# Softmax attention: VectorE's side blocks at other steps of the attention loop

## The diff under test

The side tasks `C`, `E`, `t`, `s`, `W`, `P`, `N`, `B` and `O` stand at other steps of the list. `C0` and `E0` are run for the batch one behind (-1) at the end of the list rather than for the one two behind at its start; `t0` is one step later than `P0` and `h0`; `W0`, `W1` and `P1` to `P3` stand one to a step. The inverse root's chain has one instruction less: the integer conversion is the output of the multiplication.

```diff
-    SIDE = {0: ("o3", "g3", "v0", "C0"), 1: ("a0", "C1"), 2: ("d0", "v1", "C2"), 3: ("a1", "C3"), 4: ("H0", "n0"), 5: ("P0", "h0", "t0"),
-            6: ("q0", "s0", "W0", "W1"), 7: ("Q0", "P1", "P2"), 8: ("q1", "P3"), 9: ("u0", "Q1"), 10: ("k0",), 11: ("r0", "K0"),
-            12: ("k1", "g0"), 13: ("K1",), 14: ("y0", "S0"), 15: ("w0", "S1"), 16: ("y1", "p0", "S2"), 17: ("w1", "S3"),
-            18: ("O0", "p1", "S4"), 19: ("B0", "S5"), 20: ("O1", "N0", "g1"), 21: ("B1",), 22: ("N1",), 23: ("N2",), 24: ("X0",),
-            25: ("T0", "x0"), 26: ("Z0", "X1"), 27: ("z0", "g2"), 28: ("T1", "x1"), 29: ("Z1",), 30: ("z1",), 31: ("E0",)}
-    BATCH = {"o": -1, "g3": -1, "d": -1, ...
+    SIDE = {0: ("o3", "g3", "v0", "C1"), 1: ("a0", "C2"), 2: ("d0", "v1", "C3"), 3: ("a1",),
+            4: ("H0", "n0"), 5: ("P0", "h0"), 6: ("q0", "t0"), 7: ("s0", "Q0", "W0"), 8: ("q1", "W1"), 9: ("u0", "Q1", "P1"),
+            10: ("k0", "P2"), 11: ("r0", "K0", "P3"), 12: ("k1", "g0"), 13: ("K1",), 14: ("y0", "S0"), 15: ("w0", "S1"),
+            16: ("y1", "p0", "S2"), 17: ("w1", "S3"), 18: ("O0", "p1", "S4"), 19: ("N0", "S5"), 20: ("B0", "g1"), 21: ("O1", "N1"),
+            22: ("B1",), 23: ("N2",), 24: ("X0",), 25: ("T0", "x0"), 26: ("Z0", "X1"), 27: ("z0", "g2"), 28: ("T1", "x1"), 29: ("Z1",),
+            30: ("z1", "E0"), 31: ("C0",)}
+    BATCH = {"o": -1, "C0": -1, "g3": -1, "d": -1, ...
...
-            FRONT, BACK = 14, 14
+            FRONT, BACK = 13, 14
...
-                    fc.step(v.tensor_scalar(it[:, :], it[:, :], -0.5, float(0x5f3759df), ALU.mult, ALU.add))
-                    fc.step(v.tensor_copy(ri[:, :], it[:, :]))
+                    fc.step(v.tensor_scalar(ri[:, :], it[:, :], -0.5, float(0x5f3759df), ALU.mult, ALU.add))
...
                 elif j == 1:
+                    bc.base, bc.n = BACK * r, 1
                     dve.wait_ge(S["s_done"], r + 1)
```

More of the change, by code:

```diff
@@ L1045, in softmax_attention @@
     PIECES = ("q0", "Q0", "k0", "K0", "q1", "Q1", "k1", "K1")
-    SIDE = {0: ("o3", "g3", "v0", "C0"), 1: ("a0", "C1"), 2: ("d0", "v1", "C2"), 3: ("a1", "C3"), 4: ("H0", "n0"), 5: ("P0", "h0", "t0"),
[4 rows of a table removed]
-    BATCH = {"o": -1, "g3": -1, "d": -1, "t": -1, "s": -1, "u": -1, "r": -1, "y": -1, "w": -1, "p": -1, "N": -1, "X": -1, "T": -1, "x": -1,
+    SIDE = {0: ("o3", "g3", "v0", "C1"), 1: ("a0", "C2"), 2: ("d0", "v1", "C3"), 3: ("a1",),
[5 rows of a table added]
+    BATCH = {"o": -1, "C0": -1, "g3": -1, "d": -1, "t": -1, "s": -1, "u": -1, "r": -1, "y": -1, "w": -1, "p": -1, "N": -1, "X": -1, "T": -1, "x": -1,
              "Z": -1, "z": -1, "E": -1, "C": -2, "H": -2, "h": -2, "P": -2, "W": -2, "S": -2, "O": -2, "B": -2,
              "g": 0, "v": 1, "a": 1, "n": 2, "q": 2, "k": 2, "Q": 2, "K": 2}
-    ENDING = ("-1 o3", "-1 g3", "-2 C0", "-2 C1", "-1 d0", "-2 C2", "-2 C3", "-2 H0", "-2 P0", "-2 h0", "-1 t0", "-1 s0", "-2 W0", "-2 W1",
+    ENDING = ("-1 o3", "-1 g3", "-2 C1", "-1 d0", "-2 C2", "-2 C3", "-2 H0", "-2 P0", "-2 h0", "-1 t0", "-1 s0", "-2 W0", "-2 W1",
               "-2 P1", "-2 P2", "-2 P3", "-1 u0", "-2 O0", "-2 B0", "-2 O1", "-2 B1", "-1 r0", "-2 S0", "-2 S1", "-2 S2", "-2 S3", "-2 S4",
               "-2 S5", "-1 y0", "-1 w0", "-1 p0", "-1 y1", "-1 w1", "-1 p1", "-1 N0", "-1 N1", "-1 N2", "-1 X0", "-1 T0", "-1 x0", "-1 Z0",
[1 row of a table removed]
-    LAST = ("C0", "C1", "C2", "C3", "H0", "h0", "P0", "W0", "W1", "P1", "P2", "P3", "S0", "S1", "S2", "O0", "B0", "S3", "S4", "S5", "O1", "B1")
[1 row of a table added]
+    LAST = ("C1", "C2", "C3", "H0", "W0", "W1", "P0", "h0", "P1", "P2", "P3", "S0", "S1", "S2", "O0", "B0", "S3", "S4", "S5", "O1", "B1")
     RING = 1
```

## What the kernel has to compute

```python
# x: (16, 256, 512); attention over 16 heads of 16 features, 512 queries and 512 keys a batch
scores = jnp.einsum('bhqd,bhkd->bhqk', q, k) * scale
attn = jax.nn.softmax(scores, axis=-1)
out = jnp.einsum('bhqk,bhkd->bhqd', attn, v)
out = jnp.einsum('bsf,of->bso', out, Wo) + bo
x = x + out
# router and shared expert, on layernorm(x), 4096 tokens of 512
su = x_flat @ w_shared_up
shared = jax.nn.silu(g_s) * y_s @ w_shared_down
scores = jax.nn.sigmoid(x_flat @ w_gate)          # 64 experts
_, topk_idx = jax.lax.top_k(scores, 6)
w = w / w.sum(-1, keepdims=True)
pos = cumsum of one_hot(topk_idx), per expert      # slot of a token, 256 slots each
x_disp = x_flat[token_ids] scattered to (expert, pos)
```

## Baseline

| | us |
|---|---|
| time, median of 3 runs | 2746.53 |
| the profiled execution's own time | 2753.53 |
| its span | 2751.8 |
| PE busy | 2317.9 (84%) |
| DVE busy | 1810.2 (66%) |
| ACT busy | 1195.9 (43%) |
| POOL busy | 1245.5 (45%) |
| DVE, row maxima (L1403), 1024 instructions | 650.0 busy, 338.8 idle before them |
| PE, score tiles for the maxima (L1698), 1024 instructions | 405.8 busy, 87.9 idle before them |

### Its profile

The page is one execution under the profiler, slowest core; times in us unless marked ns, Lnnn a source line. Parts: engine busy times, 40 slices in busy tenths (PEclk is TensorE's granted clock), DMA queues, the critical chain, the costliest instruction groups (busy, mean ns, idle before and its releaser), DMA issues. The chain is left out here.

```text
span 2751.8 us, 39023 instructions
## 1 busy us (share of the span) xinstructions
PE 2317.9 (84%) x10629; PEld 1089.3 (40%) x10664; DVE 1810.2 (66%) x4052; ACT 1195.9 (43%) x1683; POOL 1245.5 (45%) x1754
## 2 busy tenths in 40 slices
PE   5899896588888859999999999999999994789981
PEld 5666665244444412233332333333332221455551
DVE  7899998666666557577766666776676743344441
ACT  4332433344444414565555555555555571223330
POOL 2777772244444342334444544334455334455552
PEclk9999998799999978999999999999999996899996
DMA  6433525795000055556654654555456311899997
GB/s 247 134 99 103 160 95 197 216 302 191 0 0 0 0 107 102 106 99 157 152 149 145 168 122 129 144 135 129 112 127 118 76 57 47 230 279 284 286 263 143
DMA packets 255891, 386.00 MB, mean 140 GB/s; under 512 B 36707, under 2 KB 144739, under 8 KB 253712
## 3 DMA queue, kind: packets, MB, share of 16 engines
q1 hardware_dynamic: 205520, 276.78, 38.1%
q0 software_dynamic: 50240, 107.80, 16.1%
HBM read 215.49 MB, written 202.10 MB: 152 GB/s over the span
## 5 line engine op out<-in xcount | busy, mean ns | idle before, releaser
L1403 DVE TENSOR_REDUCE att_mx<-att_pm 128x1 f32<-128x512 f32 x1024 | 650.0, 683 | 338.8 <-PE att_pm L1698 324.1
L1565 ACT ACTIVATE att_pT<-att_pex 128x1024 f32<-128x1024 f32 x512 | 524.4, 1027 | 490.0 <-PE att_pex L1730 490.0
L1698 PE MATMUL att_pm<-att_ks,att_qs 96*128 96x512 bf16 x1024 | 405.8, 397 | 87.9 <-DVE att_mx L1403 60.2
L1730 PE MATMUL att_pex<-att_qs,att_ks 99*128 99x512 bf16 x1024 | 385.2, 383 | 2.6 <-DMA att_qs<-att_mrow 1.3
L448 PE MATMUL ssm_y<-arena 128*128 128x288 f32 x1280 | 325.5, 412 | 37.7 <-POOL arena L390 10.0
L448 PEld LDWEIGHTS ssm_y<-arena 128*128 128x128 f32 x1280 | 240.8, 191 | 122.2 <-POOL arena L391 21.6
L1432 POOL TENSOR_TENSOR att_pad<-att_zero 128x1 f32<-128x1 f32 x128 | 25.1, 196 | 574.1 <-ACT att_on L1515 368.8
L1714 PE MATMUL att_pav<-att_pT,att_va 128*32 128x512 f32 x2048 | 277.7, 615 | 3.4 <-ACT att_pT L1565 1.7
L1698 PEld LDWEIGHTS att_pm<-att_ks,att_qs 96*128 96x128 bf16 x1024 | 99.3, 97 | 433.5 <-DVE att_mx L1403 367.3
L1489 POOL DMA_INDIRECT slot_rows<-att_xr,att_target x192 | 188.7, 983 | 63.2 <-issue 63.2
L891 ACT ACTIVATE ffn_th<-ffn_pg,ffn_cc 128x512 f32<-128x512 f32 x128 | 87.9, 687 | 245.5 <-PE ffn_pv L947 245.5
(11 more groups left out here) (255 smaller groups left out, 3826.2 us busy)
## 6 DMA issues: line engine op xcount, KB each, us to landing
slot_rows<-ffn_blank SPq DMA_DIRECT2D x8, 4616.0 KB, 46.2
moe_xg<-slot_rows SPq DMA_DIRECT2D x64, 577.0 KB, 10.9
qk_parts<-att_prt SPq DMA_DIRECT2D x64, 384.0 KB, 2.5
att_qs<-qk_parts SPq DMA_DIRECT2D x192, 128.0 KB, 4.5
att_ks<-qk_parts SPq DMA_DIRECT2D x192, 128.0 KB, 7.4
ssm_wf<-in_L_ffn_w_gv SPq DMA_DIRECT2D x16, 1024.0 KB, 7.2
weighted<-att_on POOLq DMA_DIRECT2D x64, 256.0 KB, 2.7
moe_wu<-in_L_ffn_w_up SPq DMA_DIRECT2D x64, 256.0 KB, 6.3
```

The lines of the kernel that those rows point to most:

```text
L1403: nc.vector.tensor_reduce(mx[:, c:c + 1], pm[c % 2][:, :], AX.X, ALU.max).then_inc(S["mx_out"], 1)
L1565: nc.scalar.activation(pT[:, u % 2, 2 * pair:2 * pair + 2, :], pex[pair][:, :, :], ACT.Exp, scale=SCALE).then_inc(S["ex_out"], 1)
L1698: nc.tensor.matmul(pm[c % 2][:, :], qs[0:KS, s, j, q * P:(q + 1) * P], ks[0:KS, s, j, :], start=True, stop=True).then_inc(S["mx_mm"], 1)
L1730: mm = nc.tensor.matmul(pex[pair][:, k, :], ks[0:KS + PARTS, s, head, (u % 4) * P:(u % 4 + 1) * P], qs[0:KS + PARTS, s, head, :], start=Tr ...
```

## Measured

The edit saved 1.0% of the run time.

The changed kernel takes 2722.75 us (median) against 2747.15 us before; the ratio is 0.9899, 95% interval 0.9866 to 0.9932. One of the five executions after took 5220.62 us, at a granted clock of 1.0; this slow run counts in the median and not in the ratio, and no trace shows its cause. The profiled execution spans 2721.0 us, 30.8 less than the one before. Most of this lies in the attention loop. From the first batch's maxima being negated (1051.33 us into the span before, 1050.72 after) to the last batch's (2221.42 and 2193.79), the loop is 27.0 us shorter; from there to the end it is 530.38 us against 527.21.

What follows compares the result with a forecast made beforehand. TensorE was taken to bound the attention loop. 2.2 us a batch over 14 batches, about 30 us, plus 4 us for the clock, less about 5 us given back, makes some 29 us: 2717 us, between 2694 and 2740.

Steps and rivals of the forecast that it cites:

- TensorE bounds the loop: Attention loop: only TensorE's waits for VectorE and their after-costs can be won, 3.7 us in one batch of about 75.9 us.
- The 1.41 us wait at step 7: TensorE's largest wait for VectorE in the batch, at step 7; taken as wholly gone, 1.41 us.
- 0.6 us at step 22: TensorE's 1.07 us wait at step 22, half of it N1; 0.6 us counted as won.
- 0.2 us for smaller waits: Smaller TensorE waits in the batch, together 0.2 us won.
- 2.2 us of waits a batch: Sum of TensorE waits won per batch; about 30 us over the 14 batches that carry the full list.
- 4 us for the clock: Projection matmuls behind the step 7 wait, 3.10 us for 1.98; if in every second batch and half goes, 4 us won.
- 5 us given back: Loss of about 5 us from new small waits and 0.2 us of C0 behind the maxima's chain.
- the way to slower: C0 at step 31 stalls TensorE about 1.2 us, 14 times, step 7 wait only moves: 2763 us; chance of slower 0.04.

## Looking back

### Why the prediction was right, and where its terms were off

The main cause: the small blocks around steps 5 to 8 (the denominators' reciprocal, the router's weights and slots) no longer stand together in front of reductions that TensorE's next score tiles need. This takes away two waits of TensorE, up to 0.78 us at step 6 (in five of eleven batches) and 1.42 us at step 7 (in eight), and the stretch at half clock that followed them in four. With these blocks moved alone the kernel took 2731.62 us against 2765.53 (ratio 0.9893, where the whole change has 0.9899); with them alone put back, everything else as changed, it took 2770.28, and the gain was gone.

The forecast was 2717 us and a gain of about 29 us; the kernel took 2722.75, 24.4 less than before, inside the range of 2694 to 2740. That the sum came so close is in part luck: waits that it had not named made up for a new one that it had priced too low. Point by point:

- TensorE bounds the loop and only its waits, and what they cost afterwards, can be won: right. Per nine batches the loop lost 16.7 us of TensorE standing still and 4.2 us of TensorE working slowly, while VectorE's busy time rose by 20.7 us, most of it at no cost.
- The 1.41 us wait at step 7 goes: right. The two weight blocks in one step make it: with only weights and slots spread out it was gone in all eleven batches, though the reciprocal still stood in front, and with only the reciprocal moved eight batches kept one of 1.36 to 2.15 us. A late reciprocal lengthens it: in two batches of the kernel before, where VectorE stood under 1 us for the denominators, it was 0.56 and 0.66 us. "I take this wait as gone" missed what the blocks meet in their new places. The weights' second block now runs while GpSimd subtracts, and its copy takes 1.08 us for 0.17 and its scaling 1.32 for 0.41; TensorE waits 0.66 us at step 9 instead. So 0.75 us of that term was won on balance, not 1.41.
- 0.6 us at step 22: right as a size. 0.17 and 1.07 us became one wait of 0.59. Timed alone, the moves there gave a ratio of 0.9974 with an interval up to 1.0006, so their gain is seen in the trace but not shown in time.
- 0.2 us for smaller waits: too little. The 0.52 us wait at step 5 went as well, because the router's first blocks come a step earlier. These moves were not timed alone. With all changed but the reciprocal, the weights and the slots, this wait was gone and yet no time was won: TensorE's wait at step 6 was then up to 2.02 us, against at most 0.78 before. VectorE stood 27.0 us for the denominators' DMA over nine batches there, against 17.9; less than half of the difference is VectorE's coming sooner, the rest is a DMA that landed later, and why it did is not shown.
- 2.2 us of waits a batch: it was 2.0 (34.5 to 16.5 us over nine batches). The loss at GpSimd was made up by the gain at step 5 and by a wait of up to 0.78 us at step 6, which five of eleven batches had and the one that the prediction read had not.
- 4 us for the clock, "half of it goes": too little. Over eleven batches TensorE is busy 6.9 us less (813.5 us before, 806.6 after): four of them had a stretch at the lower clock before and none after, and such a batch has TensorE busy 1.4 to 2.9 us longer. How much this is worth varies from run to run: the kernel before alone ran between 2744.04 us at a mean granted clock of 0.953 and 2784.17 at 0.944. Moving the reciprocal alone (ratio 0.9941) or the weights and slots alone (0.9949) shortened the waits by only 1.4 and 1.5 us over nine batches; how much of the rest is the clock is not shown, since at a mean of 0.949 the first took 2746.84 us and the kernel before 2764.18 and 2764.67.
- 5 us given back by new small waits and the sigmoid block behind the maxima: too little in the first and too much in the second. The 0.66 us at step 9 alone makes some 9 us over 14 batches (an estimate). The sigmoid block at step 31, which was also the way to slower, cost nothing: the wait there was 0.57 us before and is 0.57 us after, because the reductions behind the block, done at 1814.77 us in one batch, free a bank for a tile that TensorE reaches only at 1817.12, after two groups of value products and a projection.

How two engines come to hold each other up: GpSimd's subtraction began at 1833.97 and took 1.15 us, and VectorE's copy, begun at 1834.07, took 1.08 where it takes 0.17 without it. A product of the slots two steps further on is longer too, again beside a subtraction (1.35 us for 0.29). With the copy and the scaling this makes 2.9 us more a batch in which VectorE counts as busy, which is more than the 20.7 us by which its busy time rose over nine batches.

```profile
1833.97 1.15 POOL L1499 TENSOR_TENSOR att_prt<-att_qf,att_prt 128x512 bf16<-128x512 f32 x1 [2.61 <-ACT att_prt L1559]
1835.19 1.16 POOL L1501 TENSOR_TENSOR att_qf<-att_qf,att_prt 128x512 f32<-128x512 f32 x1
```

The Trainium skill, in the page "SBUF — State Buffer", section "Who interferes with whom", says that GpSimd and VectorE share a pair of ports; that VectorE's copies and tensor-scalar instructions contend for it when they run in a two-port mode, where whoever issues first holds the pair for its whole instruction and the other is blocked in full; and that VectorE's instructions with two SBUF inputs contend with a GpSimd instruction that reads SBUF. The traces agree: the copy ends when the subtraction does, two additions with two inputs, put into its place in another run, took 2.32 us for 0.41, and the reductions, which read PSUM, stay at 1.29 us a pair throughout.

What is open: why the same waits bring the lower clock in one batch and not in another (a wait of 1.41 or 1.42 us alone was followed by a stretch in one batch of the kernel before and by none in two others), what moves the landing of the denominators' DMA, and how much of the 24.4 us is the clock in the timed runs.

### What to carry to other kernels

Where a second engine must free a buffer for the bounding one, place its side work so that no two blocks, and no block that waits for a DMA, stand ahead of the same hand-over, and put them beside the bounding engine's own extra work. Look at what a third engine does at the new place too: a 0.2 us block can become 1 us there. Do not price a short wait by its length alone: one of 1.4 us can cost as much again, or twice as much, through the clock, or nothing more.

### What the runs showed of the hardware

TensorE's clock fell after short waits, and irregularly. In eleven of the sixteen batches of each of the eight profiles (before, after and the six experiments), 40 batches had a wait of at least 1.33 us for VectorE, and 15 of these were below a clock of 1.00; of the other 48, whose waits for VectorE were all under 1.2 us, none was. A single wait of 1.36 to 2.15 us in eight batches of the kernel with only the reciprocal moved was never followed by it, one of 1.63 us in the kernel with only weights and slots moved was. Tiles of 512 columns then started 0.42 us apart rather than 0.22, which for 512 columns are the levels of 1.2 and 2.4 GHz, and the projections took 2.2 to 3.3 us for 1.98.

How long VectorE stood for one and the same DMA differed between runs. In the three profiles with the same steps up to the denominators' reciprocal this was 17.9 us over nine batches (the kernel before), 20.4 (only the projection's and the shared expert's sums moved) and 25.1 (only weights and slots moved).
